# Linear-attention layer of a fused four-layer kernel: statistics per tile, the transposed y in another PSUM bank, and the output projection as a split product

## The chip, the cores and the metric

The program runs on one core of a Trainium2 chip. The metric is the device time of one execution in microseconds. Most executions of this kernel agree within a few tenths of a per cent.

## The reference, cut to what matters

Four layers are run one after another on x, 8 batches of 512 tokens with 256 channels. The change touches only the third:

```
z = layernorm(x)
q, k, v = split(z @ w_qkv.T)                 # 16 heads of 16
q = fmap(q, wq_map, bq_map); k = fmap(k, wk_map, bk_map)
#   fmap(z) = concat(softmax(z W' + b), softmax(-(z W' + b)))
numer = sum over f of q * cumsum(k v)        # causal, over the tokens
denom = max(sum over f of q * cumsum(k), 1e-6)
y = numer / denom
x = x + layernorm(y @ w_out.T)
```

## The kernel before, in words

The layer (`hedgehog_layer`) works on 32 tiles of 128 tokens. A body handles one batch, that is four tiles t = 0 to 3; g is the number of the tile over all batches. Bodies 0, 1 and 7 are written out, bodies 2 to 6 are one hardware loop. Each engine has its own instruction stream in a fixed order written by hand, and the engines meet only at semaphores. Nothing plans the order at run time.

In tile g, PE runs in this order: `trans_feat` (8 transposes of the features of g, L1352), `project` and `values` of tile g+2 (split products, L85 to L87), `scores` (2 matmuls at L1358, 32 at L1363), `trans_yu` of g-1 (L1370), `out` of g-2 (L1384), at t = 1 `trans_x` of the next batch (L1332), the state part of the outputs (L1426, not at t = 0), the in-tile part (L1431), `trans_y` of g-1 (L1376), and the state update (L1442, not at t = 3).

In tile g, DVE runs: `totals` of g+1 (L1249 and L1252), `project` of g+2 (L1239, L1244, L1245), the masking of two of the four score banks (L1279), `divide` of g-1 (L1257, L1259, L1261), then by t: at t = 0 `front_stats` (four L121 over x of the next batch and the eight small instructions L123 to L134), at t = 1 `low_xT` (L1230, two) and `rest_stats` (four L121 over o of the batch before and the eight small ones), and at t < 3 the state copy or add (L1293, L1296).

ACT runs in tile g: the copies of the transposed features, `move_v`, the Relu of the other two score banks (L1166), at t = 2 and 3 two `norm_o` tiles each (L150), `move_o` of g-2, at t = 1 `move_xT`, `exps` of g+2, `move_yu` of g and `move_yT` of g-1. GpSimd (POOL) runs `share` of g+1 (L1063), `args` of g+2 (L1054, L1057), at t = 0 `fetch` (copy of x for the next transposes, L1075) and `rest_add` (x of two batches before, L1069, from body 2 on), at t = 1 the reciprocal root of the next batch, at t = 2 `root_shift` for the batch before, whose result `norm_o` waits for.

Banks around the change: bank 1 holds the transposed k features, the transposed y (columns 0 to 255) and the projected output (256 to 511). Banks 4 to 7 hold the four score banks; bank 4 serves the outputs and bank 5 the state update later in the tile. So `trans_feat` of tile g waits until ACT has copied the transposed y of g-2 (`yT_ready`), and `trans_y` waits until ACT has copied the output of two tiles before (`o_ready`).

Of the kernel before, what the change touches and what calls it, by code (L numbers as in the profile page):

```python
# [12 lines left out]
F32 = mybir.dt.float32  # L13
# [4 lines left out]
ALU = mybir.AluOpType  # L18
# [4 lines left out]
P = 128  # L23
# [66 lines left out]
def tile_of(x, b, t):  # L90

    return x[:, bass.ds(b * (TT * D) + t * D, D)]
# [6 lines left out]
class Norm:  # L99
# [16 lines left out]
    def stats(self, nc, steps, tiles, var_ready, twice=False, minus=False):  # L116

        for t in range(len(tiles)):  # L120
            steps.did(nc.vector.bn_stats(self.st[:, t, :], tiles[t]))  # L121
        steps.settle()
        steps.did(nc.vector.tensor_tensor(self.dif[:, :], self.st[:, :, 1], self.st[:, :, 4], ALU.subtract))  # L123
        steps.did(nc.vector.tensor_tensor(self.sum[:, :], self.st[:, :, 1], self.st[:, :, 4], ALU.add))  # L124
        steps.did(nc.vector.tensor_tensor(self.cv[:, :], self.st[:, :, 2], self.st[:, :, 5], ALU.add))  # L125
        steps.settle()
        steps.did(nc.vector.tensor_tensor(self.sq[:, :], self.dif[:, :], self.dif[:, :], ALU.mult))  # L127
        steps.did(nc.vector.tensor_scalar(self.mean[:, :], self.sum[:, :], -0.5 if minus else 0.5, None, ALU.mult))  # L128
        steps.settle()
        steps.did(nc.vector.scalar_tensor_tensor(out=self.v[:, :], in0=self.sq[:, :], scalar=D / 4.0,  # L130
                                                 in1=self.cv[:, :], op0=ALU.mult, op1=ALU.add))
        steps.settle()
        a, e = (1 + EPS, EPS * EPS) if twice else (1.0, EPS)
        nc.vector.tensor_scalar(self.var[:, :], self.v[:, :], a / D, e, ALU.mult, ALU.add).then_inc(var_ready, 1)  # L134
# [844 lines left out]
def hedgehog_layer(nc, s, w):  # L979
# [12 lines left out]
    with ExitStack() as ctx:  # L992
        sb = lambda n, shape, d=F32: ctx.enter_context(nc.sbuf_tensor("hh_" + n, shape, d))
        sem = lambda n: ctx.enter_context(nc.semaphore("hh_" + n))
        rows, maps, causal, bias, wo = early.rows, early.maps, early.causal, early.bias, early.wo
        later, ident4 = early.later, early.ident4
        row_sum, row_mean = sb("row_sum", [P, 2 * KC]), sb("row_mean", [P, 2 * KC, 1])
        off_mean = sb("off_mean", [P, P])
# [15 lines left out]
        yu = sb("yu", [P, FC, P])  # L1014
        den, rden = sb("den", [P, HEADS]), sb("rden", [P, HEADS, 1])
        y = sb("y", [P, HEADS, HD])
        yT = sb("yT", [P, KC, P])
        o = sb("o", [P, TT, D])
        zn = sb("zn", [P, TT, D])
        b_fq, b_fk, b_p, b_v, b_sc = bank[0], bank[1], bank[2], bank[3], bank[4:8]  # L1020
        b_yt, b_o, b_y, b_st = bank[0], bank[1], bank[4], bank[5]

        w_in, W_IN = early.loaded, early.LOADED
        fill, row_step, rows_ready, comp_done = sem("fill"), sem("row_step"), sem("rows_ready"), sem("comp_done")
# [9 lines left out]
        even_ready, odd_ready = sem("even_ready"), sem("odd_ready")  # L1034
        yu_done, yu_ready, y_done, y_ready = sem("yu_done"), sem("yu_ready"), sem("y_done"), sem("y_ready")
        st_done, st_ready = sem("st_done"), sem("st_ready")
        yT_done, yT_ready = sem("yT_done"), sem("yT_ready")
        o_done, o_ready, zn_ready, x_ready = sem("o_done"), sem("o_ready"), sem("zn_ready"), sem("x_ready")
        NG = TT * B
        ST = TT - 1  # L1040
# [78 lines left out]
        def _(act):  # L1119
            def copy(out, in_, ready):  # L1120
                nc.scalar.activation(out, in_, ACT.Copy).then_inc(ready, 1)  # L1121
# [18 lines left out]

            def move_yT(g):
                act.wait_ge(yT_done, g + 1)
                copy(yT[:, :, :], b_o[:, 0:D].rearrange("p (k i) -> p k i", k=KC), yT_ready)

            def move_o(g, t):
                act.wait_ge(o_done, g + 1)
# [45 lines left out]
                copy(wqk.high[:, k, :], bank[4 + k][:, :], w_high)  # L1192
            act.wait_ge(comp_done, KC + 1)
            copy(wv.high[:, :, :], bank[6][:, :].rearrange("p (k n) -> p k n", k=KC), w_high)
            act.wait_ge(rs_ready, 1)
            act.wait_ge(fill, 3)
            move_v(0, 0)
# [16 lines left out]
        def _(dve):  # L1214
            steps = s.steps.on(dve)

            def front_stats(b):
                nm.stats(nc, steps, [tile_of(x, b, t) for t in range(TT)], fvar_ready)

            def hold_rstd():  # L1220
                nc.vector.tensor_copy(rs[:, :], nm.rstd[:, :]).then_inc(rs_ready, 1)

            def rest_stats(b):
                dve.wait_ge(o_ready, TT * b + TT)
                nm2.stats(nc, steps, [o[:, t, :] for t in range(TT)], rvar_ready, minus=True)

            def low(m, k, from_, high, at, ready):

# [3 lines left out]
            def low_xT(b):  # L1232
                for k in range(KC):
                    low(xT, k, (b_p, b_v)[k][:, :], xT_high, KC * b + k + 1, xT_low)

            def project(g, t):

# [23 lines left out]
                nc.vector.tensor_tensor(y[:, :, :], yv[:, :, 0:HD], rden[:, :, :].to_broadcast([P, HEADS, HD]),  # L1261
                                        ALU.mult).then_inc(y_ready, 1)

            def body(b, first=False, second=False, last=False):
                for t in range(TT):
                    g = TT * b + t
                    if not (last and t == TT - 1):
                        totals(g + 1)
                    if not (last and t >= TT - 2):
                        if t == 2:  # L1270
                            dve.wait_ge(v_ready, g + 2)
                            dve.wait_ge(frstd_ready, b + 1)
                            hold_rstd()
                            dve.wait_ge(rs_ready, b + 2)
                        dve.wait_ge(arg_ready, 2 * g + 4)
                        project(g + 2, (t + 2) % TT)
                    dve.wait_ge(sc_done, g + 1)
                    for r in range(SHOWN):
                        nc.vector.tensor_tensor(att[:, r, :, :], b_sc[r][:, :].rearrange("p (c i) -> p c i", c=FC),  # L1279
                                                causal[:, :, :].to_broadcast([P, FC, P]), ALU.mult).then_inc(even_ready, 1)  # L1280
                    if not (first and t == 0):
                        divide(g - 1)
                    if t == 0 and not last:
                        front_stats(b + 1)
                    if t == 1 and not last:
                        low_xT(b + 1)
                    if t == 1 and not first:
                        rest_stats(b - 1)
# [21 lines left out]
                low(wqk, k, bank[4 + k][:, :], w_high, k + 1, w_low)  # L1310
            low(wv, slice(0, KC), bank[6][:, :].rearrange("p (k n) -> p k n", k=KC), w_high, KC + 1, w_low)
            dve.wait_ge(rs_ready, 1)
            dve.wait_ge(row_step, 3)
            project(0, 0)
            totals(0)
            dve.wait_ge(arg_ready, 2)
            project(1, 1)
            BODY = TT * 3 + 2 * Norm.STATS_STEPS
            body(0, first=True)
            body(1, second=True)  # L1320
            steps.loop(2, B - 1, body, BODY)
            body(B - 1, last=True)
            divide(NG - 1)
            rest_stats(B - 1)

        @block.tensor
        def _(pe):
# [45 lines left out]
            def trans_y(g):  # L1373
                pe.wait_ge(y_ready, g + 1)
                for k in range(KC):
                    last = nc.tensor.transpose(b_o[:, k * P:(k + 1) * P],  # L1376
                                               y[:, k * HEADS // KC:(k + 1) * HEADS // KC, :].rearrange("p h e -> p (h e)"),
                                               ident[:, :])
                last.then_inc(yT_done, 1)

            def out(g):
                pe.wait_ge(yT_ready, g + 1)
                for k in range(KC):
                    last = nc.tensor.matmul(b_o[:, D:2 * D], yT[:, k, :], wo[:, k, :], start=k == 0, stop=k == KC - 1)  # L1384
                last.then_inc(o_done, 1)

            def body(b, first=False, second=False, last=False):
                for t in range(TT):
                    g, par = TT * b + t, t % 2
                    pe.wait_ge(feat_ready, g + 1)  # L1390
                    if not (first and t < 2):
                        pe.wait_ge(y_ready, g - 1)
                        pe.wait_ge(yT_ready, g - 1)
                    trans_feat(par)
                    if not (last and t >= TT - 2):
                        if t == 2:
# [6 lines left out]
                    if not (first and t == 0):  # L1403
                        pe.wait_ge(yu_ready, g)
                        if t == 0:
                            pe.wait_ge(st_ready, ST * b)
                        else:
                            pe.wait_ge(st_ready, ST * b + t)
                    scores()
                    if not (first and t == 0):  # L1410
                        trans_yu(g - 1)
# [21 lines left out]
                                                  start=t == 0 and c == 0, stop=c == FC - 1)  # L1433
                    mm.then_inc(yu_done, 1)
                    if not (first and t == 0):
                        if not (first and t == 1):
                            pe.wait_ge(o_ready, g - 1)
# [22 lines left out]
                    mm = nc.tensor.matmul(out_k, off_mean[:, :], early.wv[:, j, :], start=False, stop=j == KC - 1)  # L1460
            mm.then_inc(comp_done, 1)
            pe.wait_ge(w_low, 1 + KC)
            pe.wait_ge(xT_low, KC)
            project(0)
            values(0)
# [8 lines left out]
            body(B - 1, last=True)  # L1474
            out(NG - 2)
            trans_yu(NG - 1)
            pe.wait_ge(o_ready, NG - 1)
            trans_y(NG - 1)
            out(NG - 1)


# [727 lines left out]
```

## Time and profile before

| what | us |
|---|---|
| median of the three runs shown | 1221.19 (1218.24 to 1223.6) |
| profiled execution: its own time | 1221.2 |
| profiled execution: span from first to last instruction | 1219.4 |
| PE busy over the span | 989.9 (81%) |
| DVE busy over the span | 834.5 (68%) |
| ACT busy over the span | 519.5 (43%) |
| POOL busy over the span | 478.7 (39%) |
| the layer's 32 tiles, first `trans_feat` to end of its last DVE statistics | 420.4 to 745.4 |

PE is the TensorE matmul unit, DVE is VectorE, ACT is ScalarE, POOL is GpSimd. A time row gives the start in us from the start of the span, then the length in us, engine, line, operation, output and inputs with their shape, and how many instructions are merged; brackets give the idle time before it and what ended it. Busy times of matmuls overlap a little, because they are pipelined; the distance between starts is the safer number.

### The profile page before, as it was taken

What the parts mean: (1) busy time and instruction counts of PE and PEld (TensorE: products, weight loads), DVE (VectorE), ACT (ScalarE), POOL (GpSimd) and SP (SyncE); (2) the same over time, 40 slices, a digit from 0 to 9 for tenths busy, and PEclk for the clock granted to TensorE, in tenths of its full rate; (3) what the DMA queues carried; (4) which work ended last, traced back from release to release, by engine and by line L of the source; (5) the groups of instructions that cost most, each with busy time, mean ns of one, the idle gap of its engine ahead of it and who ended that gap; (6) DMA issues with size and microseconds to landing.
All of it is one profiled execution on the core that took longest, in us unless ns stands there. A gap on an engine that the chain in (4) does not pass through costs nothing. (4 is left out here: it accounts for less than half of the span.)

```text
span 1219.4 us, 23483 instructions
## 1 busy us (share of the span) xinstructions
PE 989.9 (81%) x8739; PEld 797.3 (65%) x8739; DVE 834.5 (68%) x2089; ACT 519.5 (43%) x937; POOL 478.7 (39%) x396
## 2 busy tenths in 40 slices
PE   5999999998897699988898883931399999999910
PEld 4666666676675577767776762930288888888810
DVE  5688888888987577867776764657566655556316
ACT  3333433444574255555555552210055444445314
POOL 1211222222333354554555443100526676665244
PEclk9999999999999799999999997555699999999965
DMA  8000000000000000000000001800324454553255
GB/s 280 28 1 0 0 0 0 0 1 1 1 0 1 1 2 2 2 2 0 0 0 0 0 2 51 276 16 0 123 68 103 76 118 111 111 104 57 24 114 194
DMA packets 51725, 56.97 MB, mean 47 GB/s; under 512 B 11347, under 2 KB 43604, under 8 KB 51668
## 3 DMA queue, kind: packets, MB, share of 16 engines
q1 hardware_dynamic: 37794, 37.97, 9.5%
q0 software_dynamic: 12288, 17.05, 8.7%
q10 hardware_dynamic: 1586, 1.19, 0.3%
q8 instruction: 37, 0.61, 0.2%
q14 instruction: 20, 0.16, 0.0%
HBM read 35.09 MB, written 21.10 MB: 46 GB/s over the span
## 5 line engine op out<-in xcount | busy, mean ns | idle before, releaser
L140 POOL TENSOR_TENSOR ln_rstd<-ln_var,ln_mhalf 128x4 f32<-128x4 f32 x72 | 78.1, 1086 | 303.2 <-DVE ln_var L134 303.2
L1642 POOL DMA_INDIRECT acc_dram<-moe_o,moe_mine x64 | 107.5, 1679 | 111.6 <-ACT moe_o L1688 94.5
L1894 DVE TENSOR_TENSOR moe_h<-bank,moe_gate 128x512 f32<-128x512 f32 x64 | 44.2, 691 | 99.4 <-PE bank L87 99.4
L1063 POOL TENSOR_TENSOR hh_feat<-hh_ex,hh_rtot 128x1024 f32<-128x1024 f32 x32 | 62.0, 1939 | 122.2 <-DVE hh_rtot L1252 122.2
L1633 POOL DMA_INDIRECT moe_got<-z_dram,moe_mine x64 | 71.3, 1113 | 96.6 <-DVE moe_mine L1859 77.4
L85 PE MATMUL bank<-moe_rh,moe_wl 128*128 128x512 f32 x256 | 101.8, 398 | 1.5 <-issue 1.5
L86 PE MATMUL bank<-moe_rl,moe_wh 128*128 128x512 f32 x256 | 100.3, 392 | 0.0
L87 PE MATMUL bank<-moe_rh,moe_wh 128*128 128x512 f32 x256 | 100.2, 391 | 0.0
L1698 ACT ACTIVATE moe_gate<-bank 128x512 f32<-128x512 f32 x64 | 38.3, 598 | 84.5 <-PE bank L87 84.5
L85 PE MATMUL bank<-moe_wh,moe_hl 128*128 128x256 f32 x256 | 72.9, 285 | 0.0
L87 PE MATMUL bank<-moe_wh,moe_hh 128*128 128x256 f32 x256 | 72.4, 283 | 0.0
L86 PE MATMUL bank<-moe_wl,moe_hh 128*128 128x256 f32 x256 | 72.4, 283 | 0.0
L1352 PE MATMUL bank<-ident,hh_feat 128*128 128x128 f32 x256 | 37.8, 295 | 22.6 <-ACT hh_yT L1121 17.1
L85 PEld LDWEIGHTS bank<-moe_rh,moe_wl 128*128 128x128 f32 x256 | 48.5, 189 | 11.7 <-issue 1.8
L87 PEld LDWEIGHTS bank<-moe_rh,moe_wh 128*128 128x128 f32 x256 | 48.3, 189 | 10.3
L86 PEld LDWEIGHTS bank<-moe_rl,moe_wh 128*128 128x128 f32 x256 | 48.5, 189 | 9.5
L121 DVE BATCH_NORM_STATS2 ln_stats<-x 128x6 f32 (+1 forms) x128 | 44.7, 411 | 11.3 <-PEq L992 6.3
L1166 ACT ACTIVATE hh_att<-bank 128x512 f32<-128x512 f32 x64 | 34.7, 596 | 36.9 <-PE bank L1363 36.9
L86 PEld LDWEIGHTS bank<-moe_wl,moe_hh 128*128 128x128 f32 x256 | 49.1, 192 | 0.3
L1054 POOL TENSOR_TENSOR hh_ex<-hh_p,hh_pmax 128x512 f32<-128x512 f32 x32 | 33.9, 1060 | 39.1 <-DVE hh_pmax L1244 37.0
L85 PEld LDWEIGHTS bank<-moe_wh,moe_hl 128*128 128x128 f32 x256 | 49.0, 192 | 0.3
L87 PEld LDWEIGHTS bank<-moe_wh,moe_hh 128*128 128x128 f32 x256 | 49.0, 192 | 0.0
(279 smaller groups left out, 2964.1 us busy)
## 6 DMA issues: line engine op xcount, KB each, us to landing
moe_raw<-in_w SPq DMA_DIRECT2D x24, 512.0 KB, 4.8
x<-in_x SPq DMA_DIRECT2D x8, 512.0 KB, 12.1
z_dram<-moe_o SPq DMA_DIRECT2D x8, 512.0 KB, 4.3
acc_dram<-moe_zeros SPq DMA_DIRECT2D x8, 512.0 KB, 4.9
cl_y<-acc_dram SPq DMA_DIRECT2D x8, 512.0 KB, 4.8
out<-cl_y SPq DMA_DIRECT2D x8, 512.0 KB, 3.2
moe_got<-z_dram,moe_mine POOLq DMA_INDIRECT x64, 2.8
acc_dram<-moe_o,moe_mine POOLq DMA_INDIRECT x64, 3.9
```

The lines of the kernel that those rows point to most:

```text
L85: nc.tensor.matmul(out, sl, mh, start=first, stop=False)
L86: nc.tensor.matmul(out, sh, ml, start=False, stop=False)
L87: return nc.tensor.matmul(out, sh, mh, start=False, stop=last)
L121: steps.did(nc.vector.bn_stats(self.st[:, t, :], tiles[t]))
L140: pool.tensor_tensor(self.rstd[:, :], self.var[:, :], self.mhalf[:, :], ALU.pow).then_inc(rstd_ready, 1)
L1063: pool.tensor_tensor(feat[:, par, :].rearrange("p (h e) -> p h e", e=HD), ex[:, :, :, :].rearrange("p h s e -> p (h s) e"), rtot[:, :, :]. ...
L1166: nc.scalar.activation(att[:, r, :, :], b_sc[r][:, :].rearrange("p (c i) -> p c i", c=FC), ACT.Relu).then_inc(odd_ready, 1)
L1352: mm = nc.tensor.transpose((b_fq, b_fk)[i][:, c * P:(c + 1) * P], feat[:, par, f:f + P], ident[:, :])
L1633: pool.indirect_dma_start(got[:, e % 2, j, :], None, s.z_dram, rows_of(e, j))\
L1642: pool.indirect_dma_start(s.acc_dram, rows_of(e, j), o[:, j, :], None, compute_op=ALU.add)\
L1698: nc.scalar.activation(gate[:, q % 2, :], bank[2 + q % 2][:, :], ACT.Silu).then_inc(gate_ready, 1)
L1894: nc.vector.tensor_tensor(h[:, q % 2, :], bank[4 + q % 2][:, :], gate[:, q % 2, :], ALU.mult)\
```

## The change

The statistics of a batch are no longer taken in one block of four L121. One L121 over x (of the batch after the next) and one over o are issued in each tile, and only the eight small instructions stay at t = 0 and t = 1. The transposed y goes to bank 6, which is the third score bank. ACT copies it rounded to `yT.high`, a new DVE instruction `low_yT` writes the remainder `yT.low`, and `out` becomes three matmuls per k with a split weight `wo.high`/`wo.low`, made once in the prologue. `scores`, `trans_feat`, `trans_y` and `out` wait for other semaphores accordingly.

```diff
 def stats: for t in range(len(tiles)): self.tile_stats(...)
+           self.whole_stats(nc, steps, var_ready, twice, minus)
+def tile_stats(self, nc, steps, tile, t):
+    steps.did(nc.vector.bn_stats(self.st[:, t, :], tile))
+def whole_stats(...):   # the eight small instructions, unchanged
...
-yT = sb("yT", [P, KC, P])
+yT = Split(sb, "yT", [P, KC, P], full=False)
+wo = Split(sb, "wo", [P, KC, D], full=False)
+b_turned = bank[6]
 # ACT
-copy(yT[:, :, :], b_o[:, 0:D]..., yT_ready)
+copy(yT.high[:, :, :], b_turned[:, 0:D]..., yT_high)
 # ACT, prologue, after wv.high
+copy(wo.high[:, :, :], early.wo[:, :, :], wo_high)
 # DVE, prologue, after wv.low
+dve.wait_ge(wo_high, 1)
+nc.vector.tensor_tensor(wo.low, early.wo, wo.high, ALU.subtract).then_inc(wo_low, 1)
...
+for t in range(TT): front_tile(1, t)          # after project(1, 1)
 # DVE, tile t of body b
     totals(g + 1)
+    if not (first and t < 2): low_yT(g - 2)    # waits yT_high, reads bank 6
     project(g + 2, ...); mask two score banks; divide(g - 1)
-    if t == 0 and not last: front_stats(b + 1)
+    if t == 0 and not last: nm.whole_stats(nc, steps, fvar_ready)
     if t == 1 and not last: low_xT(b + 1)
-    if t == 1 and not first: rest_stats(b - 1)
+    if not (near or last): front_tile(b + 2, t)
+    if not (first and t < 2): rest_tile(g - 2, (t - 2) % TT)   # waits o_ready(g-1); at t == 1 also whole_stats
     state copy or add
 # PE
-trans_y writes b_o[:, 0:D], after pe.wait_ge(o_ready, g - 1)
+trans_y writes b_turned[:, 0:D], without that wait
-out: wait yT_ready; per k matmul(b_o[:, D:2*D], yT[:, k, :], wo[:, k, :])
+out: wait yT_low;   per k product(nc, b_o[:, D:2*D], yT.parts(k), wo.parts(k))
 # PE, ahead of trans_feat
     pe.wait_ge(y_ready, g - 1)
-    pe.wait_ge(yT_ready, g - 1)
+    pe.wait_ge(o_ready, g - 2)
 # PE, ahead of scores
+    pe.wait_ge(yT_low, g - 1)
 # PE, prologue, ahead of project(0)
+pe.wait_ge(wo_low, 1)
```

In the epilogue DVE runs `low_yT(NG-2)`, `divide`, `low_yT(NG-1)` and only the last two L121 before the small instructions.

## Rows read from the trace of the kernel before

**Rows 1.** Waits, 400 to 750 us: waiting instruction, releaser, total us, times, longest.
```profile
PE bank L1352 <- ACT hh_yT L1121: 17.1, 30, 1.0
...
PE bank L1376 <- ACT hh_o L1121: 7.7, 6, 1.3
...
PE bank L1426 <- DVE hh_att L1279: 2.7, 5, 0.5
```

**Rows 2.** Windows: tiles 0 to 3 of body 3, then tile 3 of body 4.
```profile
539.60:548.03 8.43, 7.99 (x129) 6.26 (x129) 6.10 (x14) 4.74 (x9) 6.34 (x5) 1.00 0.00 0
548.03:558.21 10.18, 9.86 (x169) 8.03 (x169) 9.94 (x24) 6.04 (x11) 5.98 (x5) 1.00 0.00 0
558.21:570.06 11.85, 9.07 (x160) 7.08 (x161) 7.77 (x22) 5.71 (x11) 5.18 (x5) 0.99 0.00 0
570.06:580.96 10.90, 10.13 (x128) 8.10 (x129) 6.42 (x12) 5.82 (x11) 4.02 (x3) 0.85 0.00 0
611.42:620.80 9.38, 8.61 (x129) 6.75 (x129) 6.42 (x12) 5.71 (x11) 4.03 (x3) 1.00 0.00 0
```

**Rows 3.** Timeline of PE: first transposes of bodies 1, 2, 4, 5 and 7.
```profile
458.82 1.06 PE L1352 MATMUL bank<-ident,hh_feat 128*128 128x128 f32 x8 [0.71 <-ACT hh_yT L1121]
...
498.15 1.07 PE L1352 MATMUL bank<-ident,hh_feat 128*128 128x128 f32 x8 [0.72 <-ACT hh_yT L1121]
...
580.96 1.06 PE L1352 MATMUL bank<-ident,hh_feat 128*128 128x128 f32 x8 [0.72 <-ACT hh_yT L1121]
...
620.80 1.06 PE L1352 MATMUL bank<-ident,hh_feat 128*128 128x128 f32 x8 [0.71 <-ACT hh_yT L1121]
...
703.70 1.06 PE L1352 MATMUL bank<-ident,hh_feat 128*128 128x128 f32 x8 [0.71 <-ACT hh_yT L1121]
```

**Rows 4.** Timeline, end of tile 0 of body 3; last, all L123 (min/median/max ns).
```profile
546.05 0.42 DVE L1261 TENSOR_TENSOR hh_y<-bank,hh_rden 128x256 f32<-128x256 f32 x1
546.39 1.40 DVE L121 BATCH_NORM_STATS2 ln_stats<-x 128x6 f32 x4
546.64 2.38 POOL L1069 TENSOR_TENSOR x<-x,hh_zn 128x1024 f32 x1
...
547.83 1.21 DVE L123 TENSOR_TENSOR ln_dif<-ln_stats 128x4 f32<-128x4 f32 x1
...
549.81 0.29 DVE L1293 COPY hh_state<-bank 128x128 f32<-128x128 f32 x1
...
L123 DVE TENSOR_TENSOR ln_dif<-ln_stats x15: 165/166/1216, 430.7 to 744.4; 128x4 f32<-128x4 f32 x15
```

**Rows 5.** Timeline, tile 1 of body 3: DVE totals, PE scores, PE state part.
```profile
550.02 1.21 DVE L1249 TENSOR_REDUCE hh_tot<-hh_ex 128x64 f32<-128x1024 f32 x1
...
551.02 0.60 PE L1358 MATMUL bank<-hh_ident,hh_later 128*128 128x512 bf16 x2
...
551.26 0.55 DVE L1252 RECIPROCAL hh_rtot<-hh_tot 128x64 f32<-128x64 f32 x1
...
555.04 1.07 PE L1426 MATMUL bank<-hh_qT,hh_state 32*32 32x128 f32 x32
```

**Rows 6.** Timeline, end of tile 2 of body 3.
```profile
566.86 1.09 ACT L150 ACTIVATE hh_zn<-hh_o,ln_shift,ln_rstd 128x256 f32<-128x256 f32 x2 [2.79 <-POOL ln_shift L146]
...
568.27 0.44 PE L1376 MATMUL bank<-ident,hh_y 128*128 128x128 f32 x2 [1.28 <-ACT hh_o L1121]
```

**Rows 7.** Prices: a low part (by line); projection before; a split projection in layer one.
```profile
L1230 DVE TENSOR_TENSOR hh_xT_low<-bank,hh_xT_high 128x512 fp32r<-128x512 f32 x16 | 10.2, 681 | 0.4 <-ACT hh_xT_high L1121 0.4
...
553.15 1.03 PE L1384 MATMUL bank<-hh_wo,hh_yT 128*128 128x256 f32 x4
...
287.23 0.36 PE L85 MATMUL bank<-gau_wo_high,gau_oT_low 128*128 128x256 f32 x1 [2.02 <-DVE gau_oT_low L385]
...
287.89 0.28 PE L87 MATMUL bank<-gau_wo_high,gau_oT_high 128*128 128x256 f32 x1
```

**Rows 8.** Timeline of the layer's prologue: the last low part that PE waits for.
```profile
409.13 0.69 DVE L1230 TENSOR_TENSOR hh_wv_low<-bank,hh_wv_high 128x512 fp32r<-128x512 f32 x1 [2.15 <-ACT hh_wv_high L1121]
```

More of the change, by code:

```diff
@@ L120, in stats, with whole_stats @@
         for t in range(len(tiles)):
-            steps.did(nc.vector.bn_stats(self.st[:, t, :], tiles[t]))
+            self.tile_stats(nc, steps, tiles[t], t)
+        self.whole_stats(nc, steps, var_ready, twice, minus)
+    def tile_stats(self, nc, steps, tile, t):
+        steps.did(nc.vector.bn_stats(self.st[:, t, :], tile))
+    def whole_stats(self, nc, steps, var_ready, twice=False, minus=False):
         steps.settle()
@@ L994, in hedgehog_layer @@
         sem = lambda n: ctx.enter_context(nc.semaphore("hh_" + n))
-        rows, maps, causal, bias, wo = early.rows, early.maps, early.causal, early.bias, early.wo
+        rows, maps, causal, bias = early.rows, early.maps, early.causal, early.bias
         later, ident4 = early.later, early.ident4
@@ L1020, in hedgehog_layer @@
         b_fq, b_fk, b_p, b_v, b_sc = bank[0], bank[1], bank[2], bank[3], bank[4:8]
-        b_yt, b_o, b_y, b_st = bank[0], bank[1], bank[4], bank[5]
+        b_yt, b_o, b_y, b_st, b_turned = bank[0], bank[1], bank[4], bank[5], bank[6]
         w_in, W_IN = early.loaded, early.LOADED
@@ L1036, in hedgehog_layer @@
         st_done, st_ready = sem("st_done"), sem("st_ready")
-        yT_done, yT_ready = sem("yT_done"), sem("yT_ready")
+        yT_done, yT_high, yT_low = sem("yT_done"), sem("yT_high"), sem("yT_low")
+        wo_high, wo_low = sem("wo_high"), sem("wo_low")
         o_done, o_ready, zn_ready, x_ready = sem("o_done"), sem("o_ready"), sem("zn_ready"), sem("x_ready")
@@ L1142, in move_yT @@
                 act.wait_ge(yT_done, g + 1)
-                copy(yT[:, :, :], b_o[:, 0:D].rearrange("p (k i) -> p k i", k=KC), yT_ready)
+                copy(yT.high[:, :, :], b_turned[:, 0:D].rearrange("p (k i) -> p k i", k=KC), yT_high)
             def move_o(g, t):
@@ L1215, in _, with front_tile, rest_tile @@
             steps = s.steps.on(dve)
-            def front_stats(b):
-                nm.stats(nc, steps, [tile_of(x, b, t) for t in range(TT)], fvar_ready)
+            def front_tile(b, t):
+                nm.tile_stats(nc, steps, tile_of(x, b, t), t)
             def hold_rstd():
                 nc.vector.tensor_copy(rs[:, :], nm.rstd[:, :]).then_inc(rs_ready, 1)
-            def rest_stats(b):
-                dve.wait_ge(o_ready, TT * b + TT)
-                nm2.stats(nc, steps, [o[:, t, :] for t in range(TT)], rvar_ready, minus=True)
+            def rest_tile(g, t):
+                dve.wait_ge(o_ready, g + 1)
+                nm2.tile_stats(nc, steps, o[:, t, :], t)
+                if t == TT - 1:
+                    nm2.whole_stats(nc, steps, rvar_ready, minus=True)
             def low(m, k, from_, high, at, ready):
@@ L1234, in low_xT, with low_yT @@
                     low(xT, k, (b_p, b_v)[k][:, :], xT_high, KC * b + k + 1, xT_low)
+            def low_yT(g):
+                dve.wait_ge(yT_high, g + 1)
+                nc.vector.tensor_tensor(yT.low[:, :, :], b_turned[:, 0:D].rearrange("p (k i) -> p k i", k=KC),
+                                        yT.high[:, :, :].bitcast(F32), ALU.subtract).then_inc(yT_low, 1)
             def project(g, t):
@@ L1262, in divide, with body @@
                                         ALU.mult).then_inc(y_ready, 1)
-            def body(b, first=False, second=False, last=False):
+            def body(b, first=False, near=False, last=False):
                 for t in range(TT):
@@ L1268, in body @@
                         totals(g + 1)
+                    if not (first and t < 2):
+                        low_yT(g - 2)
                     if not (last and t >= TT - 2):
@@ L1283, in body @@
                     if t == 0 and not last:
-                        front_stats(b + 1)
+                        nm.whole_stats(nc, steps, fvar_ready)
                     if t == 1 and not last:
                         low_xT(b + 1)
-                    if t == 1 and not first:
-                        rest_stats(b - 1)
+                    if not (near or last):
+                        front_tile(b + 2, t)
+                    if not (first and t < 2):
+                        rest_tile(g - 2, (t - 2) % TT)
                     if t < ST:
@@ L1312, in _ @@
             dve.wait_ge(rs_ready, 1)
+            dve.wait_ge(wo_high, 1)
+            nc.vector.tensor_tensor(wo.low[:, :, :], early.wo[:, :, :], wo.high[:, :, :].bitcast(F32), ALU.subtract)\
+                .then_inc(wo_low, 1)
             dve.wait_ge(row_step, 3)
@@ L1317, in _ @@
             project(1, 1)
+            for t in range(TT):
+                front_tile(1, t)
             BODY = TT * 3 + 2 * Norm.STATS_STEPS
             body(0, first=True)
-            body(1, second=True)
-            steps.loop(2, B - 1, body, BODY)
+            steps.loop(1, B - 2, body, BODY)
+            body(B - 2, near=True)
             body(B - 1, last=True)
+            low_yT(NG - 2)
             divide(NG - 1)
-            rest_stats(B - 1)
+            low_yT(NG - 1)
+            rest_tile(NG - 2, TT - 2)
+            rest_tile(NG - 1, TT - 1)
         @block.tensor
@@ L1375, in trans_y @@
                 for k in range(KC):
-                    last = nc.tensor.transpose(b_o[:, k * P:(k + 1) * P],
+                    last = nc.tensor.transpose(b_turned[:, k * P:(k + 1) * P],
                                                y[:, k * HEADS // KC:(k + 1) * HEADS // KC, :].rearrange("p h e -> p (h e)"),
@@ L1381, in out @@
             def out(g):
-                pe.wait_ge(yT_ready, g + 1)
+                pe.wait_ge(yT_low, g + 1)
                 for k in range(KC):
-                    last = nc.tensor.matmul(b_o[:, D:2 * D], yT[:, k, :], wo[:, k, :], start=k == 0, stop=k == KC - 1)
+                    last = product(nc, b_o[:, D:2 * D], yT.parts(k), wo.parts(k), k == 0, k == KC - 1)
                 last.then_inc(o_done, 1)
@@ L1392, in body @@
                         pe.wait_ge(y_ready, g - 1)
-                        pe.wait_ge(yT_ready, g - 1)
+                    if not (first and t < 3):
+                        pe.wait_ge(o_ready, g - 2)
                     trans_feat(par)
@@ L1408, in body @@
                             pe.wait_ge(st_ready, ST * b + t)
+                    if not (first and t < 2):
+                        pe.wait_ge(yT_low, g - 1)
                     scores()
@@ L1435, in body @@
                     if not (first and t == 0):
-                        if not (first and t == 1):
-                            pe.wait_ge(o_ready, g - 1)
                         trans_y(g - 1)
@@ L1476, in _ @@
             trans_yu(NG - 1)
+            trans_y(NG - 1)
             pe.wait_ge(o_ready, NG - 1)
-            trans_y(NG - 1)
             out(NG - 1)
```

## The prediction

> **What bounds the kernel now.** I read the waits of the layer first, then its tiles as windows, then the timeline of one body. The waits of PE show what the change aims at: 17.1 us in 30 waits of `trans_feat` for the copy of the transposed y, 7.7 us in 6 waits of `trans_y` for the copy of an output, and 2.7 us for the masked scores [rows 1]. The windows show that PE is nearly full in tiles 0 and 1, and that DVE is full in tile 1 (9.94 of 10.18 us). Tile 2 is the long one with slack on both [rows 2]. Tile 3 has two lengths. It is 9.38 us at a granted clock of 1.00 and 10.90 us where the clock fell to the lower level at its start (0.85 in the window), after the two stalls of tile 2. The first transposes of the bodies show how often: body 4 takes 39.84 us, the pairs 2 and 3, and 5 and 6, take 82.81 and 82.90 us, so four bodies are 1.6 us longer each, 6.3 us in all; body 1, without `rest_add`, takes 39.33 us [rows 3]. So the bound is a chain that passes from PE to DVE and back in each tile. What a removed wait is worth depends on whether DVE is ready by then.
>
> **Tile 0.** The wait for the copied y (about 0.4 us) goes; the copy of o that `trans_feat` now waits for was made more than 1 us earlier. So 8.43 becomes 8.0 us. `low_yT` costs nothing here, since DVE waits for PE behind `totals`; without that cover it would cost its 0.4 us.
>
> **DVE at the end of tile 0, bodies 2 to 6.** Before, the four L121 (1.40 us, 0.35 each) run beside POOL's `rest_add`, which lasts from 546.64 to 549.02. The first small instruction then takes 1.21 us instead of 0.17 and ends with that add; the state copy follows at 549.81 [rows 4]. Now the small instructions come first, at about 546.4, and the L121 behind them. The add still starts at 546.64, because its place on POOL hangs on the same tile. I take it that some small instruction stands until 549.02 again. The block then ends where it ended before, at 549.8, and the two L121 (0.7, with a wait between them 0.8) no longer have a cover. The state copy comes at 550.6 and `totals` at 550.8 instead of 550.02: the spread statistics have 0.7 us less work here and are still 0.8 us later.
>
> The Trainium skill (SBUF — State Buffer, Who interferes with whom) has the rule for this: a DVE instruction with two SBUF inputs and a GpSimd instruction that reads SBUF exclude each other for a whole instruction, and the one that starts first keeps the port. By that rule the new order loses its cover, as above; the 1.21 us that end with the add agree. Without a lock the tile-0 work would end near 548.2, and tile 1 would be the rival "free block" below.
>
> **Tile 1, bodies 2 to 6.** PE arrives 0.4 us earlier but `scores` now waits for `low_yT`, behind `totals`. Totals to reciprocal is 1.24 us, reciprocal to the next DVE instruction 0.47 [rows 5]. `low_yT` has no row. Its nearest are the `divide` multiply of the same 128x256 from PSUM, 0.42 us [rows 4], and the low part of twice the size, 0.68 us [rows 7]; I take 0.4, with a range of 0.35 to 0.7. So 550.8 + 1.24 + 0.47 + 0.4 + 0.1 for the semaphore = 553.0, where `scores` began at 551.02. From there to L1426 PE has its own unbroken work, 4.0 us before [rows 5]. `out` changes from 1.03 us for four records to about 0.94 for six (287.23 to 287.89 plus 0.28) [rows 7], 0.1 less. So L1426 starts at 556.9 instead of 555.04, and the next `trans_feat`, which loses its 0.33 us wait, at 559.7 instead of 558.21. Tile 1 takes 559.7 - 547.6 = 12.1 us, 1.9 more than before. In bodies without the add it loses its wait and takes about 9.7.
>
> **Tile 2.** The four L121 of `rest_stats` shrink to two, so DVE recovers 0.6 us: the statistics and the next totals are 0.6 us late, not 1.2. `root_shift` sits on POOL behind `args`, which follow the totals, so the shift, `norm_o` (566.86 before, [rows 6]) and the copy of o are 0.6 us late: the copy ends at 568.8. Before, `trans_y` stood 1.28 us for it [rows 6], and `trans_feat` then about 1 us for the copy of y. Now the wait for o stands at the next `trans_feat`, with `trans_y` and the state update already done by 568.75. It starts at 568.9 instead of 570.06. Tile 2 takes 9.2 instead of 11.85 us. The new L121 over o waits there on DVE with the state add and `totals` behind it; DVE stood idle for PE and ACT at this place, so this costs nothing.
>
> **Tile 3.** The wait for y (0.7) goes. `totals` waits for the exponentials, ready at 569.8, then `low_yT` ends at 572.0, and PE arrives at 571.9. Behind `low_yT`, the projection's three DVE instructions and the masking end at 575.2, so L1426 starts there and the tile ends at 577.7: 8.8 us against 9.38 at full clock. The cheaper `out` is worth nothing here and in tiles 0 and 2, as PE waits for the mask.
>
> **Sum.** A body of the loop takes 8.0 + 12.1 + 9.2 + 8.8 = 38.1 against 39.84 us at full clock: 1.7 each, 8.5 for bodies 2 to 6. Body 1, with no add to block, saves 0.4 + 0.4 + 2.2 + 0.5 = 3.5. Body 0 saves 1.0 (two waits for y of 0.3 to 0.7, a little more in tile 3). Body 7 and the epilogue save 1.5: three waits for y of 0.3 to 0.5, two L121 fewer at the very end (0.7), less two exposed `low_yT`. The prologue loses 0.7: `project(0)` waits for `wo.low`, which stands on DVE behind the 0.69 us of `wv.low` and has its size [rows 8]. Together 13.8 us. The clock: the double stall of tile 2 that preceded each fall is gone, worth 6.3 us. A new stall of about 2.4 us stands in tile 1, between dense projections and dense scores. A stall of 2.02 us in layer one, with dense work on both sides, was followed by no fall [rows 7], so most of these should pass; I put one fall at 1.6 us. That makes 13.8 + 6.3 - 1.6 = 18.5 us. From the profiled execution's 1221.2 (span 1219.4 and 1.8 around it), which equals the median of the runs shown, 1202.7; I say 1202.
>
> **The rivals.**
> - Forecast, 55%: the block at tile 0, few clock falls: 1197 to 1207, likeliest 1202.
> - The clock falls as often as before, now after the stall of tile 1, 20%. For it: that stall is longer than the 1.28 us one. Against: the work around it is dense. Time: 1221.2 - 13.8 = 1207, and with `low_yT` at 0.7 us in some 20 tiles where DVE is on the path (0.3 x 20 = 6) 1213.
> - Free block, 13%: DVE gets its small instructions through before or between POOL's copy and add. For it: they now ask at 546.4, before the add starts. Against: POOL's copy runs until 546.7 and its add follows at once, and the eight instructions have gaps. Then `totals` of tile 1 is ready by 548.5, tile 1 takes 9.7, 2.4 less in five bodies: 1202 - 12 = 1190.
> - No change that can be measured, 7%: the wait of `scores` on a DVE that is late in every tile, where the new L121 over o holds `totals` back: 0.4 us in each of 32 tiles (12.8 us) takes the 13.8 back, and falls stay: 1219.
> - Slower, 5%: the lower clock. The stall of tile 1 makes it fall and it stays down into tile 2. At 1.6 us per stretch, it must hold for more than (13.8 + 6.3) / 1.6 = 13 stretches, two in nearly every body, before the kernel is slower than now; at three in each of seven bodies (21) it costs 33.6 against 20.1: 1235. The trace has single stretches only within the loop.
> - That `out` isn't what it says, or that yT has no effect, is not among these: its gain is hidden in three of four tiles either way.
>
> **How the numbers follow.** A difference of 0.5% (6 us) is about what a measurement of this kernel can tell from no change. The first three cases, and not quite all of the second's tail, are faster by more: 0.88. Within 0.5%: 0.07. Slower: 0.05. The range reaches from the free block, 1190, to the upper end of the repeated falls, 1212.
>
> **What would show it.** In the profile after: no wait of L1352 for a copy of y, and none of L1376 for o. `low_yT` near 0.4 us. In bodies 2 to 6 one of L123 to L127 at tile 0 that ends with L1069, the L121 behind it, and a stall of PE near 2.4 us ahead of L1358 in tile 1. Bodies near 38 us, body 1 near 35.8. Few stretches at the lower clock. The prediction is wrong if bodies 2 to 6 are not shorter than 39 us at full clock, if tile 1 has no such stall, or if the falls remain four or more.

## The result and the profile after

The changed kernel takes 1216.19 us (median of 9 runs, 1215.08 to 1218.39) beside 1219.95 us for the kernel before on the same chip. The ratio is 0.9965, with an interval of 0.9952 to 0.9978. So it is faster by 0.35%, about 4 us, where 1202 and a range of 1190 to 1212 were forecast. That is clear of 1, but inside the half per cent that the prediction counted as no change. The profiled execution has a span of 1215.4 us.

The waits of PE in the layer (400 to 750 us; waiting instruction, releaser, total us, times, longest) answer to [rows 1]:

```profile
PE bank L1459 <- DVE hh_att L1299: 16.4, 18, 2.2
...
PE bank L1388 <- DVE hh_yT_low L1251: 12.6, 6, 2.3
...
PE bank L1464 <- DVE hh_att L1299: 2.3, 6, 1.4
```

Both waits that the change aimed at are gone: none for the copy of y is left, and none of the transposes of y for the copy of o. Two others stand in their place. The 12.6 us of `scores` (L1388) for `low_yT` were forecast. The state part (L1459) waits 16.4 us for the masked scores, where it waited 2.7 us before. Waits for the mask were forecast in tiles 0, 2 and 3, but none of that length: 14 of the 16.4 us are one wait of 1.65 to 2.2 us in tile 2 of seven bodies, and the rest are waits of 0.2 us.

The four tiles of body 3 as windows (length, then busy time of PE, weight loads, DVE, ACT and POOL, then the granted clock) answer to [rows 2]:

```profile
537.50:545.44 7.94, 7.69 (x131) 6.30 (x130) 6.78 (x14) 5.22 (x11) 5.86 (x5) 1.00 0.00 0
545.44:557.26 11.82, 9.56 (x179) 8.02 (x170) 11.29 (x28) 5.92 (x12) 6.48 (x5) 1.00 0.00 0
557.26:569.40 12.14, 9.95 (x172) 8.01 (x163) 9.18 (x19) 5.20 (x11) 5.17 (x5) 0.89 0.00 0
569.40:578.22 8.82, 8.55 (x136) 7.20 (x131) 7.42 (x15) 5.63 (x12) 4.03 (x3) 0.96 0.00 0
...
638.72:649.96 11.24, 8.83 (x172) 7.22 (x163) 8.87 (x19) 4.29 (x10) 5.18 (x5) 1.00 0.00 0
```

The last row is tile 2 of body 5, at full clock. Tile 0 was forecast at 8.0, tile 1 at 12.1 and tile 3 at 8.8 us. They are 7.94, 11.82 and 8.82. Tile 2 was forecast at 9.2 and takes 12.14 us; before it took 11.85 [rows 2]. The whole gap lies there. A part of it is a fall of the clock (0.89 in this window, 0.96 in tile 3); without one tile 2 takes 11.24 us. The timeline of that tile shows where the rest comes from; the last two rows are the same place in the kernel before:

```profile
559.68 0.36 DVE L1251 TENSOR_TENSOR hh_yT_low<-bank,hh_yT_high 128x256 fp32r<-128x256 f32 x1
559.85 1.93 POOL L1073 TENSOR_TENSOR hh_feat<-hh_ex,hh_rtot 128x1024 f32<-128x1024 f32 x1 [4.34 <-DVE hh_rtot L1270]
559.96 1.84 DVE L1232 COPY hh_rs<-ln_rstd 128x4 f32<-128x4 f32 x1
...
562.03 0.75 DVE L1257 SCALAR_TENSOR_TENSOR hh_p<-bank,hh_rs,hh_bias_wide 128x512 f32<-128x512 f32 x1 [0.23 <-DVE hh_rs L1232]
...
565.43 1.08 PE L1459 MATMUL bank<-hh_qT,hh_state 32*32 32x128 f32 x32 [2.12 <-DVE hh_att L1299]
...
561.17 0.11 DVE L1221 COPY hh_rs<-ln_rstd 128x4 f32<-128x4 f32 x1
561.34 1.94 POOL L1063 TENSOR_TENSOR hh_feat<-hh_ex,hh_rtot 128x1024 f32<-128x1024 f32 x1 [4.28 <-DVE hh_rtot L1252]
```

A copy of 128x4 numbers (`hold_rstd`, L1232) takes 1.84 us and ends with POOL's `share` (L1073), which began 0.11 us ahead of it. DVE runs it once per batch, at t = 2, behind `totals`; it keeps the norm factors of the next batch. The list of DVE's instructions ahead of the prediction leaves it out. In the kernel before it began 0.17 us ahead of `share` and took 0.11 us. The projection, the mask and PE's state part are late by as much. At tile 0 the statistics show what was forecast: one small instruction, `ln_cv`, stands until the end of `rest_add`.

```profile
543.54 1.04 POOL L1085 COPY z<-x 128x1024 f32 x1
...
544.29 0.31 DVE L131 TENSOR_TENSOR ln_dif<-ln_stats 128x4 f32<-128x4 f32 x1
544.53 0.15 DVE L132 TENSOR_TENSOR ln_sum<-ln_stats 128x4 f32<-128x4 f32 x1
544.54 2.39 POOL L1079 TENSOR_TENSOR x<-x,hh_zn 128x1024 f32 x1
544.60 2.35 DVE L133 TENSOR_TENSOR ln_cv<-ln_stats 128x4 f32<-128x4 f32 x1
...
547.61 0.43 DVE L126 BATCH_NORM_STATS2 ln_stats<-x 128x6 f32 x1
```

The clock falls in four bodies of the loop, as before, but at other places: in tile 2 of bodies 2, 3 and 4 (12.30, 12.14 and 11.91 us), and in tile 1 of body 6 (13.03 us). Body 5 has the same wait of 2.12 us in tile 2 and no fall. It takes 39.55 us, bodies 2 to 4 take 1.1 to 1.2 us more.

### The profile page after: what moved, and what is told of

It reads as the page before. It is cut to its first block and busy times, and to the rows that moved or that the text cites. A ratio compares the mean times of both kernels' runs of the same rounds, so it can differ in the third digit from the quotient of the medians.

```text
span 1215.4 us, 23604 instructions
## 1 busy us (share of the span) xinstructions
PE 980.8 (81%) x8771; PEld 800.0 (66%) x8803; DVE 866.3 (71%) x2122; ACT 518.1 (43%) x938; POOL 478.3 (39%) x396
## 5 line engine op out<-in xcount | busy, mean ns | idle before, releaser
L1073 POOL TENSOR_TENSOR hh_feat<-hh_ex,hh_rtot 128x1024 f32<-128x1024 f32 x32 | 62.0, 1937 | 122.5 <-DVE hh_rtot L1270 122.5
L126 DVE BATCH_NORM_STATS2 ln_stats<-x 128x6 f32 (+1 forms) x128 | 46.4, 413 | 11.3 <-PEq L1000 6.3
L1720 ACT ACTIVATE moe_o<-bank 128x512 f32<-128x512 f32 x32 | 19.1, 598 | 65.3 <-PE bank L87 65.3
```

What stands on the lines that cost most here:

```text
L126: steps.did(nc.vector.bn_stats(self.st[:, t, :], tile))
L1073: pool.tensor_tensor(feat[:, par, :].rearrange("p (h e) -> p h e", e=HD), ex[:, :, :, :].rearrange("p h s e -> p (h s) e"), rtot[:, :, :]. ...
```

## The experiments

Differences of a few us between kernels are read from their medians and, where that is too coarse, from the lengths of bodies in the profiles. Each ratio is to the kernel before on the same chip.

### The copy of the factors ahead of the low part

```diff
 # DVE, tile t, on the changed kernel
     totals(g + 1)
+    if t == 2 and not last:
+        dve.wait_ge(v_ready, g + 2); dve.wait_ge(frstd_ready, b + 1)
+        hold_rstd()
     if not (first and t < 2): low_yT(g - 2)
     ...
-        if t == 2: (the two waits); hold_rstd(); dve.wait_ge(rs_ready, b + 2)
+        if t == 2: dve.wait_ge(rs_ready, b + 2)
```

> The changed kernel, with one move on DVE: at t = 2 the copy of the norm factors (hold_rstd, 128x4) stands ahead of low_yT instead of behind it. In the profile after, this copy takes 1.84 us (559.96 to 561.80) and ends with POOL's share (559.85 to 561.78); before it took 0.10 us and started 0.17 us ahead of share. Theory P (port): low_yT pushed the copy behind the start of share, and the two exclude each other. The copy then takes 0.10 us again, tile 2 of bodies 1 to 6 falls from about 12.2 to 9.3 to 10.5 us, and the time from 1216 to 1204 (7 bodies x 1.7 us), or 1198 if the four falls of the clock behind it (about 1.6 us each) go as well. Rival L (load): what makes tile 2 long is DVE's added work in the tile (low_yT 0.36, two L126), and the copy's length is only waiting that something else would take over: under 0.4 us per body, 1213 to 1216.

Measured: 1202.87 us (1201.58 to 1204.36), ratio 0.9851 (0.9824 to 0.9878). All copies of the factors, first of this run and then of the changed kernel, by line (min/median/max ns), and tiles 0 to 3 of body 4 and tile 1 of body 3 as windows:

```profile
L1232 DVE COPY hh_rs<-ln_rstd x8: 104/105/163, 402.4 to 668.8; 128x4 f32<-128x4 f32 x8
...
L1232 DVE COPY hh_rs<-ln_rstd x8: 161/1841/1909, 402.4 to 682.1; 128x4 f32<-128x4 f32 x8
...
571.13:579.07 7.94, 7.68 (x131) 6.30 (x131) 6.78 (x14) 5.21 (x11) 5.86 (x5) 1.00 0.00 0
579.07:590.90 11.83, 9.56 (x178) 8.02 (x171) 11.30 (x28) 5.92 (x12) 6.47 (x5) 1.00 0.00 0
590.90:600.51 9.61, 8.82 (x171) 7.21 (x163) 7.16 (x19) 4.41 (x10) 5.18 (x5) 1.00 0.00 0
600.51:609.06 8.55, 8.23 (x129) 6.89 (x131) 7.56 (x16) 6.42 (x13) 4.01 (x3) 1.00 0.00 0
539.61:552.99 13.38, 11.12 (x178) 9.49 (x171) 11.38 (x28) 5.93 (x12) 6.48 (x5) 0.87 0.00 0
```

Moving one instruction of 0.1 us past one of 0.36 us is worth 13 us. Tile 2 is 9.61 us, inside the 9.3 to 10.5 of Theory P, and the rival (under 0.4 us per body) falls. The body sums to 37.93 us, where the prediction had 38.1. The last row shows the one fall of the clock that is left in the loop: a tile 1 at 0.87 is 1.55 us longer than one at 1.00. Theory P had 1204 us with the falls left and 1198 with them gone. One fall is left of four, and yet the time is the first of the two. So that number was met partly by luck. By the profiles the stretch from the first transposes of body 0 to those of body 7 is 14.6 us shorter: 11.1 us are the shorter tiles 2 of seven bodies, not 12, and 3.5 us the falls, not 4.8.

### The same instruction in another form, at its changed place

```diff
-nc.vector.tensor_copy(rs[:, :], nm.rstd[:, :]).then_inc(rs_ready, 1)
+nc.vector.tensor_reduce(rs[:, :], nm.rstd[:, :].rearrange("p (t o) -> p t o", o=1), AX.X, ALU.max).then_inc(rs_ready, 1)
```

> The changed kernel with the copy of the factors at its changed place, behind low_yT, but written as a tensor_reduce (maximum over an axis of length 1) instead of a tensor_copy: same 128x4 values, same waits, same order, another form of instruction. Theory P (port): what excludes POOL's share is the form, not the place. The Trainium skill (SBUF - State Buffer, Who interferes with whom) states that a copy can enter a 2-port mode and exclude GpSimd, and that a tensor_reduce never does. The instruction then takes 0.1 to 0.2 us although share has started, and the time is that of the run with the copy ahead, 1202.9 (1200 to 1206). Rival: whatever stands at this place waits for share (a semaphore or a dependence that the profile puts on the copy): still 1.84 us and 1216.

Measured: 1202.16 us (1201.32 to 1202.24), ratio 0.9851 (0.9831 to 0.9872). The timeline of a tile 2:

```profile
591.75 0.36 DVE L1251 TENSOR_TENSOR hh_yT_low<-bank,hh_yT_high 128x256 fp32r<-128x256 f32 x1
591.91 1.93 POOL L1073 TENSOR_TENSOR hh_feat<-hh_ex,hh_rtot 128x1024 f32<-128x1024 f32 x1 [4.35 <-DVE hh_rtot L1270]
592.03 0.14 DVE L1232 TENSOR_REDUCE hh_rs<-ln_rstd 128x4 f32<-128x4 f32 x1
```

`share` has begun 0.12 us ahead, as in the changed kernel, and the instruction takes 0.14 us all the same. Order, waits and data are those of the changed kernel; only the form differs. That excludes a semaphore or a dependence as the cause of the 1.84 us, and an effect of the low part's load. The rule of the Trainium skill (SBUF — State Buffer, Who interferes with whom), by which a copy can exclude GpSimd and a tensor_reduce on this chip does not, agrees with 1.84 against 0.14 us.

### One foreign instruction in the kernel before, ahead of the copy and behind it

```diff
 # DVE of the kernel before, tile 2
+nc.vector.bn_stats(spare[:, 0:6], bias_wide[:, 0, :, :]...)   # first run: here
 hold_rstd()
+nc.vector.bn_stats(spare[:, 0:6], bias_wide[:, 0, :, :]...)   # second run: here instead
```

> The kernel before, with one added DVE instruction of about 0.4 us per body: at t = 2, ahead of hold_rstd, a bn_stats over 256 columns of a constant tile into a spare tile, which nobody reads. It has one SBUF input and waits for nothing. Theory P: it alone pushes the copy behind the start of share, so the copy takes about 1.8 instead of 0.10 us and tile 2 grows by 1.7 to 2.2 us in 7 bodies: 1220 + 12 to 15 = 1232 to 1235. Rival L: it costs its own 0.4 us in 7 bodies at most, 1220 to 1223.

> The control of the run with the added instruction: the same bn_stats of about 0.4 us behind hold_rstd instead of ahead of it. Both theories expect the copy at 0.10 us and at most 0.4 us in each of 7 bodies: 1220 to 1223. If it comes out as long as the one ahead, the order does not matter and P falls.

Measured: ahead 1226.88 us (ratio 1.0046, 1.0030 to 1.0061), behind 1222.30 us (ratio 1.0008, 0.9995 to 1.0020). The copies, and tiles 2 and 3 of body 2, of the run with the instruction ahead:

```profile
L1222 DVE COPY hh_rs<-ln_rstd x8: 164/1836/1904, 402.1 to 688.6; 128x4 f32<-128x4 f32 x8
...
519.40:532.89 13.49, 10.44 (x160) 7.97 (x161) 9.24 (x23) 5.60 (x11) 5.18 (x5) 0.87 0.01 4
532.89:542.27 9.38, 8.55 (x127) 6.74 (x129) 6.98 (x12) 5.71 (x11) 4.02 (x3) 1.00 0.01 2
```

The copies, with the instruction behind:

```profile
L1222 DVE COPY hh_rs<-ln_rstd x8: 103/105/164, 402.5 to 681.0; 128x4 f32<-128x4 f32 x8
```

An instruction of 0.37 us between the reciprocal and the copy is enough to lose the race: the long copies are there in a kernel that has nothing of the change. The time was 1226.9 and not 1232 to 1235. Tile 2 of the seven bodies grew by 1.1 to 1.65 us (13.49 against 11.84 in body 2), 10.9 us in all. But the clock now falls in tile 2 of bodies 1 to 4, and only body 6 still has its fall in tile 3; the others take 9.38 there and not 10.90 us or more [rows 2]. So three of the four long tiles 3 are gone, 4.7 us. The rest, 6.2 us, is what the stretch from body 0 to body 7 grew by in the profile; the medians are 5.3 us apart.

The falls in tile 2 cost nothing here: tile 2 takes 13.49 us in body 2 with a fall and 13.49 us in body 5 without one. PE in tile 2 of body 2, from the state part to the next `trans_feat`, one narrow window of it, and then PE in body 5:

```profile
528.12 1.45 PE L1428 MATMUL bank<-hh_qT,hh_state 32*32 32x128 f32 x32 [2.56 <-DVE hh_att L1281]
...
528.40:528.90 0.50, 0.50 (x24) 0.50 (x17) 0.40 (x1) 0.00 (x0) 0.50 (x1) 0.78 0.00 0
...
531.37 0.69 PE L1378 MATMUL bank<-ident,hh_y 128*128 128x128 f32 x2
...
532.89 1.06 PE L1354 MATMUL bank<-ident,hh_feat 128*128 128x128 f32 x8 [0.42 <-ACT hh_yT L1122]
...
655.57 0.44 PE L1378 MATMUL bank<-ident,hh_y 128*128 128x128 f32 x2 [0.89 <-ACT hh_o L1122]
...
657.36 1.06 PE L1354 MATMUL bank<-ident,hh_feat 128*128 128x128 f32 x8 [0.97 <-ACT hh_yT L1122]
```

The fall does not lie in the wait for the mask; it begins about 0.5 us behind its end. But what PE loses by it, it would otherwise stand for the copies of o and y: 0.89 and 0.97 us at full clock, nothing and 0.42 us with the fall. The expectation had left out that waits behind a fall can take it up. In the changed kernel those waits are gone (0.22 us for o is left in body 5), and there the same kind of fall costs 1.1 to 1.2 us.

### POOL's add at another place

```diff
 # POOL
-if t == 0 and not (first or second): rest_add(b - 2)
+if t == 3 and not first: rest_add(b - 1)       # and none ahead of root_shift(B - 1) in the epilogue
```

> The changed kernel with hold_rstd ahead of low_yT and, in addition, POOL's rest_add of a batch moved from t = 0 of the body after the next to t = 3 of the next body, where POOL stands idle for over 3 us. In the profile after, ln_cv takes 2.35 us at the end of tile 0 (544.60 to 546.95) and ends with that add; scores of tile 1 then wait 2.26 us. Theory P: the small statistics run at 0.17 us each, the wait of scores goes, tile 1 of bodies 2 to 5 falls from 11.8 to about 9.7 us: 5 x 2.1 = 10.5 us below the run that only moves the copy, 1188 to 1194. Rival: the block at tile 0 is hidden by PE's own work or a wait takes its place: the same time as the run that only moves the copy, 1198 to 1204.

> The changed kernel with rest_add moved to t = 3 and the copy of the factors left behind low_yT. With the copy ahead the same move was worth 12.3 us (1202.9 to 1190.6). If the two blocks add, 1216.2 - 12.3 = 1204. If the later totals of tile 1 hid part of the block at tile 2, or the falls of the clock follow the 2.1 us wait of tile 2, less is left: 1206 to 1210. I expect 1205.

> The kernel before with rest_add alone moved to t = 3. There the four bn_stats ran beside the add, and the first small instruction stood 1.05 us for it, in bodies 2 to 6. PE and DVE reach the state part of tile 1 nearly together in that kernel (DVE's mask ends 0.1 us ahead), so 1.05 us less on DVE moves tile 1 by 0.1 to 0.3 us, and tile 2 by what totals then come earlier, up to 0.5: 1217 to 1220. Rival: the block of 1.05 us is on the path in full, 5 bodies: 1215.

Measured: with the copy ahead 1190.58 us (ratio 0.9747, 0.9721 to 0.9773), with the copy behind 1203.05 us (0.9860, 0.9840 to 0.9881), on the kernel before 1222.61 us (1.0014, 1.0000 to 1.0028). Tiles 1 and 2 of body 4 with the copy ahead:

```profile
573.08:582.72 9.64, 9.57 (x179) 8.02 (x171) 9.21 (x23) 5.94 (x12) 4.99 (x4) 1.00 0.00 0
582.72:592.32 9.60, 8.82 (x170) 7.21 (x163) 7.16 (x19) 4.40 (x10) 5.19 (x5) 1.00 0.00 0
```

The block at tile 0 costs the changed kernel 12 to 13 us, with or without the other one: 1202.9 to 1190.6, and 1216.2 to 1203.1. With the copy ahead 1.55 us of it are the one fall of the clock, which goes too. The two blocks add up. Tile 1 falls from 11.83 to 9.64 us, and the loop has no fall of the clock. In the kernel before the same move brings nothing, against my 1217 to 1220. Its tiles 1 and 2 are 0.05 and 0.29 us shorter, but the clock falls in five bodies of the loop, not four: bodies 2 to 6 together take 205.53 against 205.55 us.

### The parts of the change by themselves

The first run is the kernel before with the transposed y in bank 6 and the waits that belong to it; the projection stays one fp32 product of y and waits for the copy, and so do `scores`. The second is the kernel before with the spread statistics only.

```diff
 # first run, PE
-pe.wait_ge(yT_ready, g - 1)  ahead of trans_feat;  pe.wait_ge(o_ready, g - 1)  ahead of trans_y
+pe.wait_ge(o_ready, g - 2)   ahead of trans_feat;  pe.wait_ge(yT_ready, g - 1) ahead of scores
 # second run, DVE
-front_stats(b + 1) at t = 0, rest_stats(b - 1) at t = 1
+whole_stats at t = 0, front_tile(b + 2, t) and rest_tile(g - 2, ...) in each tile
```

> The kernel before with one part of the change: the transposed y in the bank of the third scores, with the waits that belong to it (scores wait for the copied y of g-2, trans_feat for o, trans_y for no copy). The projection stays one fp32 product, there is no low part, the statistics stay in blocks. Theory P (the copy of the factors lost its place because of low_yT): that copy stays at 0.10 us, no wait of trans_feat for y, tile 2 about 10.4 us as the wait for o moves behind trans_y and the state update. Bodies near 37.4 us at full clock, 1204, and 1198 if the falls of the clock go too. Rival L (any saved PE wait ends in a wait for DVE): over 1214, as the full change.

> The kernel before with another part alone: one bn_stats over x and one over o per tile, the small instructions first at t = 0. Banks, projection and all else as before. My theory: at tile 0 the small instructions end with POOL's rest_add as before, with two bn_stats behind them uncovered, so totals of tile 1 are 0.8 us later and recover 0.6 us at the end of tile 1: tile 1 near 11.0 instead of 10.2 us, tile 2 near 11.3 instead of 11.85. 1221 to 1224, no gain. Rival: spreading is what gains, as the last bn_stats leave the path to the shift: 1210 to 1216.

Measured: the bank alone 1195.84 us (ratio 0.9791, 0.9771 to 0.9811), the spread statistics alone 1219.65 us (ratio 0.9981, 0.9968 to 0.9995). Tiles 0 to 3 of body 4 with the bank alone:

```profile
567.00:574.94 7.94, 7.91 (x130) 6.20 (x128) 6.50 (x14) 5.06 (x11) 5.86 (x5) 1.00 0.00 0
574.94:585.22 10.28, 9.86 (x179) 8.04 (x169) 10.01 (x25) 6.13 (x13) 6.46 (x5) 1.00 0.00 0
585.22:595.75 10.53, 9.05 (x170) 7.12 (x161) 7.55 (x22) 4.40 (x10) 5.17 (x5) 1.00 0.00 0
595.75:604.25 8.50, 8.45 (x128) 6.78 (x129) 6.12 (x11) 6.41 (x13) 4.01 (x3) 1.00 0.00 0
```

The end of tile 0 and tiles 1 and 2 of body 4 with the spread statistics alone:

```profile
584.54 2.37 POOL L1077 TENSOR_TENSOR x<-x,hh_zn 128x1024 f32 x1
584.60 2.33 DVE L133 TENSOR_TENSOR ln_cv<-ln_stats 128x4 f32<-128x4 f32 x1
...
585.91:596.64 10.73, 9.87 (x168) 8.03 (x169) 10.40 (x27) 6.04 (x11) 5.99 (x5) 1.00 0.00 0
596.64:607.83 11.19, 9.07 (x161) 7.09 (x161) 8.05 (x18) 5.71 (x11) 5.18 (x5) 1.00 0.00 0
```

The bank is worth 25 us, more than the whole change, and with it no fall of the clock is left in the loop. Its body takes 37.25 us, where 37.4 was expected, and the time is 2 us below the lower of the two that Theory P named. The statistics alone shift 0.55 us into tile 1 and take 0.66 us out of tile 2 (10.18 and 11.85 before, [rows 2]): near nothing, slightly better than I expected.

### Versions that are faster than both

> All but the split product: the bank, the spread statistics, and rest_add at t = 3 as in the run at 1190.6 us. The projection is one fp32 product of y, there is no low_yT and no wo.high or wo.low. If the split product earns something, this is slower than 1190.6 (its fp32 projection is 0.1 to 0.2 us longer in each of 32 tiles: up to 1196). If it only costs (0.36 us of DVE per tile, scores gated by it, 0.7 us in the prologue, low parts in the epilogue), this is faster: 1184 to 1188. I expect the second, 1187.

> The kernel before with the bank and rest_add at t = 3, the statistics in blocks and the projection in fp32. Against the run with the spread statistics beside it, it tells what spreading is worth once POOL's add no longer stands against the small instructions. Blocks put 0.7 us more on DVE at the ends of tiles 0 and 1: 0 to 0.7 us in each of tiles 1 and 2. 1187 to 1195; I expect 1190. If it is as fast or faster than the other, spreading is worth nothing here.

Measured: bank, spread statistics and the late add 1187.44 us (ratio 0.9730, 0.9708 to 0.9751); the same with the statistics in blocks 1192.60 us (0.9765, 0.9745 to 0.9786). Body 4 takes 35.84 us with spread statistics (first transposes at 563.40 and 599.24) and 36.49 with blocks (566.55 and 603.04), so spreading is worth 0.65 us a body once POOL's add is out of its way. With the split product body 4 takes 35.75 us (run at 1190.6 us), without it 35.84: in the bodies the split gains next to nothing and costs nothing once `low_yT` is harmless. Of the 3.3 us between the spans of these two (1188.7 and 1185.4) 1.9 lie ahead of the first body (its first transposes at 421.26 and 419.37), where the split has its weight parts. But that start differs by up to 1.6 us between kernels that are alike there (419.71 and 421.30 in the two runs of the copy above), so the share of the prologue stays open.

The last run moves POOL's reciprocal root for the shift ahead of `args`:

```diff
 # POOL, on the version at 1187.44 us
     share(g + 1, (t + 1) % 2)
+    if t == 2 and not first: root_shift(b - 1)
     args(g + 2)
-    if t == 2 and not first: root_shift(b - 1)
```

> The fastest kernel so far (bank, spread statistics, rest_add at t = 3, fp32 projection: 1187.4 us) with POOL's root_shift at t = 2 ahead of args instead of behind it. There trans_feat of tile 3 still stands 0.5 us for the copy of o, which stands on ACT behind norm_o and the shift (588.93 to 589.13); DVE's L126 over o stands 2.2 us for the same copy. Expected if this wait is the last one on the path: the shift comes 1.8 us earlier, the copy of o 1.3 us earlier, the exponentials at most 0.3 us earlier since args move back by 1.2 us, tile 2 gets 0.5 us shorter in 6 bodies: 1184.4. Rival: the exponentials of the next tile, now behind args that are 1.2 us later, take its place: 1187 to 1189.

Measured: 1184.92 us (1184.61 to 1185.72), ratio 0.9700 (0.9684 to 0.9716), 3% below the kernel before and 31 us below the changed one. The wait of `trans_feat` for o, 2.7 us in 6 times, is gone, and tile 2 takes 9.0 instead of 9.6 us.

## Why the prediction was wrong, by its steps

- **Tile 0: held.** 7.94 against 8.0 us. The wait for y went, and DVE's new 0.36 us lay in its wait for PE.
- **The block at the end of tile 0: held.** `ln_cv` stood 2.35 us until POOL's add ended, the two L126 came behind it, and `totals` of tile 1 was late. Moving the add removed it.
- **Tile 1: held.** 11.82 against 12.1 us (9.75 against 9.7 in body 1, which has no add), with a wait of 2.3 us ahead of `scores` where 2.4 was forecast. `low_yT` is 0.36 us, taken as 0.4.
- **Tile 2: the step that failed.** The prediction said of it that "the statistics and the next totals are 0.6 us late", and carried 9.2 us from there. It counted `low_yT` as its own length. It did not ask what stood behind `low_yT` on DVE: the copy of the factors, 0.1 us long, which began 0.17 us ahead of POOL's `share` before. An added 0.36 us ahead of it exceeded that margin, and the copy took 1.84 to 1.91 us in each of 7 bodies. The argument for tile 0 used an exclusion between DVE and POOL, but for statistics with two SBUF inputs. The copy has one, and the run with a tensor_reduce shows that its exclusion hangs on its form; the prediction did not mention this copy. With the copy out of the race tile 2 takes 9.61 us. So another 0.4 us were missing from the forecast: PE stands 0.5 us for the copy of o there, where the forecast had 0.15. The last 0.9 us of the 12.14 are the fall of the clock.
- **Tile 3: held roughly.** The 8.82 us above contain the end of a fall; at full clock it is 8.55 against 8.8 us. And the cheaper projection was indeed worth nothing in the bodies.
- **The clock: missed.** The forecast took one fall in place of four, and the loop has four again. Three follow the wait of 2.1 us in tile 2 that the long copy makes, though body 5 has that wait without a fall; the fourth is in tile 1. With the copy ahead of `low_yT` one fall is left, in tile 1 and of 1.55 us, as forecast. Four falls were one of the prediction's own signs of being wrong, and so was a body of 39 us or more at full clock; body 5 takes 39.55.
- **The sum.** With this one term put right the time is 1202.9 us, where 1202 was said. That it comes so near is partly luck: tile 2 is 0.4 us longer than forecast and tiles 1 and 3 together 0.5 us shorter. Of the way back from the changed kernel, 14.6 us in the profiles and 13.3 in the medians, 11.1 us are the shorter tiles 2 and 3.5 us the falls.
- **The rivals.** None named this mechanism. The one at 1219 ("DVE late in every tile") was near in time and wrong in place: beyond what was forecast, DVE was late in one tile of four.

## What to carry to other kernels

When an instruction is inserted into an engine's stream, look at more than its length: look at what stands behind it, and by what margin that instruction now starts ahead of something it excludes. A margin of 0.17 us decided over 11 us here, and over some falls of the clock with them, and a tiny copy is as exposed as a large one. Such a copy can be kept out of the race by its place or by its form. And try the parts of a change alone: one of three brought more than all together. A lower clock, too, is worth only what no later wait takes up.

## What the runs showed of the hardware

- A 128x4 copy on DVE took 0.10 us when it began 0.17 us ahead of POOL's 128x1024 multiply, and 1.84 us when it began 0.11 us behind it. The same values through a tensor_reduce took 0.14 us beside the same multiply.
- When one POOL instruction followed another at once, DVE got two of its small instructions with two SBUF inputs through before the third stood for the second POOL instruction (544.54, 544.60). This is so in each of the bodies 2 to 6. So only one instruction of the block was held in full; the ones behind it ran when the POOL instruction had ended.
- What a fall of the clock costs depends on the waits behind it: about 1.55 us at the start of a busy tile, 1.1 to 1.2 us in tile 2 of the changed kernel, and nothing in tile 2 of the kernel before with the added instruction, where PE would have stood 0.89 and 0.97 us for two copies.
